# A fused attention and feed-forward kernel: transposed copies of context and weights as inputs, the transposes on chip taken out, and another order on every queue

### What is the reference?

```python
# x, ctx: (16, 256, 512) float32; W1: (2048, 512); W2: (512, 2048)
def xattn(q, k, v):                       # 8 heads over the sequence axis, 32 rows each
    qh, kh, vh = (a.reshape(16 * 8, 32, 512) for a in (q, k, v))
    sm = softmax(einsum('bdm,bdn->bmn', qh, kh) / sqrt(32), axis=-1)
    return einsum('bmn,bcn->bcm', sm, vh).reshape(16, 256, 512)

def act_quant(x):                         # per token, to 127 levels
    scale = 127 / clip(max(abs(x), -1), 1e-5)
    return clip(round(x * scale), -128, 127) / scale

def weight_quant(w):                      # one scale for the matrix, to -1, 0, 1
    scale = 1 / clip(mean(abs(w)), 1e-5)
    return clip(round(w * scale), -1, 1) / scale

def bitlinear(x, w):
    return einsum('bsd,fd->bsf', act_quant(x), weight_quant(w))

x = x + xattn(layernorm(x), ctx, ctx)
x = x + bitlinear(silu(bitlinear(layernorm(x), W1)), W2)
```

### What was edited?

The host hands over, besides x and the context, a copy of the context with the contraction on the partitions (values_t) and both weight matrices transposed. A tile's values are loaded by DMA straight into vt; the transposes of context and weights, and the copies after them, are gone. A weight quarter is quantised and then converted to float16 in place by ScalarE; both matrices pass through the late buffer, W2's quarter after W1's has been converted, and no longer through the probabilities. The one large fill with -1 becomes four smaller ones of 32-bit words. PLAN and ORDER are new on every engine, and the DMA queue of SyncE now follows them too. The core of the diff:

```diff
+EARLY = 2
+MINUS_ONES = unpack("f", pack("HH", 0xBC00, 0xBC00))[0]
...
-    vt=[-7],
-    vt_evac=[-8],
...
+    values=[13, 17, 19, 19],
+    sums=[-2, 2, 4, 4, 6, 6, 6, 6],
...
+    load=[-56],
+    load_v=[11],
+    stack_qh=[-30],
+    stack_kh=[-30],
+    stack_ql=[-28],
+    stack_kl=[-31],
+    xr=[10],
+    crow=[-2],
+    store=[46],
...
 WEIGHTS = dict(
-    abs=[-25, -23, -17, -16, -15, -9, -6, -2],
-    sum=[-14, 1],
-    quantise=[-14, -12, -11, -4, 2, 5, 9, 15],
-    groups=[-13, -12, -12, -7, -4, -3, -2, -1, 5, 8, 11, 13, 15, 17, 21, 23],
+    load=[-46, -43, -40, -35, -23, -20, -19, -19],
+    rows=[-36, -35, -12, -9],
+    abs=[-32, -25, -24, -24, -14, -9, -9, -7],
+    sum=[-29, -7],
+    quantise=[-24, -23, -22, -21, -7, -6, -5, 4],
+    convert=[-23, -21, -16, -15, -4, -3, -1, 6],
 )
...
+ 'pe': ['key_norm', 'maxima', 'values', 'ct', 'xqt', 'first', 'denominators', 'second', 'ht'],
+ 'sp': ['xr', 'stack_kh', 'crow', 'stack_ql', 'store', 'stack_qh', 'load', 'stack_kl', 'load_v']}
...
-        wraw = [probs[:, :, :, :].rearrange("p c h m -> p (c h m)"), late[:, :]]
+        wraw = late[:, :]
...
+            def fetch(slot, off):
+                r = slot.ring(off)
+                t = slot.at(1, off, 0)
+                wait(sp, kl_done, slot, 1, off - RING, 1)
+                sp.dma_start(cs[:, r, :], ci_t[t, :, :, :]).then_inc(c_loaded[r], 16)
+                wait(sp, xn_done, slot, 1, off - RING, 1)
+                sp.dma_start(xs[:, r, :], xi_t[t, :, :, :]).then_inc(x_loaded[r], 16)
+
             def load(slot, off):
+                if slot.b + off >= EARLY:
+                    fetch(slot, off)
+
+            def load_values(slot, off):
+                k = slot.ring(off) % 2
+
+                wait(sp, pv_done, slot, NC, off - 2, NC)
+                sp.dma_start(vt[:, k, :, :], values_t[slot.at(1, off, 0), :, :, :]).then_inc(vt_loaded[k], 16)
+
+            def stack_rows(slot, off, part, done, dst, groups, stacked):
+                r, k = slot.ring(off), slot.ring(off) % 2
+
+                wait(sp, st_done, slot, UNITS, off - RING, UNITS)
+                wait(sp, done, slot, 1, off, 1)
+                for g in groups:
+                    sp.dma_start(dst[DH * g:DH * (g + 1), r, :, :], part[:, k, :]).then_inc(stacked[r], 16)
...
+            def weights_load(k, q):
+                part = slice(q * F, (q + 1) * F)
+                if k == 1:
+                    sp.wait_ge(w_conv, q + 1)
+                sp.dma_start(wraw[:, part], (w1t_in, w2t_in)[k][:, part]).then_inc(w_loaded[k][q], 16)
...
+            for t in range(EARLY):
+                fetch(Slot(t), 0)
...
-            def values_t_evac(slot, off):
-                wait(act, vt_done, slot, 1, off, 1)
-
-                wait(act, pv_done, slot, NC, off - 2, NC)
-                act.copy(vt[:, slot.ring(off) % 2, :, :], bank_a[:, :].rearrange("p (c t) -> p c t", t=P)).then_inc(vt_evac, 1)
...
+            def weights_convert(k, q):
+                act.wait_ge(w_step, WS * k + 6 + 2 * q)
+                dst = w1t[:, q:q + 1, :].rearrange("p c f -> p (c f)") if k == 0 else w2t[:, NC * q:NC * (q + 1), :].rearrange("p g d -> p (g d)")
+                act.activation(dst, low_half(wraw[:, q * F:(q + 1) * F]), ACT.Copy, bias=-OFFSET).then_inc(w_conv, 1)
...
-            dve.memset(ks[3 * DH:P, :, :, :], -1.0).then_inc(minus_ones, 1)
...
+            def weights_rows(k):
+
+                rows = ks[3 * DH:P, k, :, :].rearrange("p h m -> p (h m)").bitcast(f32)
+                dve.memset(rows, MINUS_ONES).then_inc(minus_ones, 1)
...
-                    wait(pe, vt_evac, slot, 1, off, 1)
+                    pe.wait_ge(vt_loaded[k], slot.half(off))
...
-                    last = pe.matmul(pv[DH * h:DH * (h + 1), :], vt[:, k, c, h:P:TH], probs[:, c, h, :],
+                    last = pe.matmul(pv[DH * h:DH * (h + 1), :], vt[:, k, c, DH * h:DH * (h + 1)], probs[:, c, h, :],
...
-            def values_transpose(slot, off):
-                r = slot.ring(off)
-                pe.wait_ge(c_loaded[r], slot.lap(off, 16))
-                bank_free(pe, BANK_A, slot, off, place("vt", 0))
-                for j in range(NC):
-                    last = pe.transpose(bank_a[:, j * P:(j + 1) * P], cs[:, r, j * P:(j + 1) * P], idf[:, :])
-                last.then_inc(vt_done, 1)
...
-            def weights_transpose(k, n):
-                q, g = divmod(n, 2)
-                bank = (bank_b, (dn, bank_b)[k])[n % 2]
-                if g == 0:
-                    pe.wait_ge(w_step, WS * k + 6 + 2 * q)
-
-                if k == 1:
-                    pe.wait_ge(w_evac, WG + n)
-                elif n >= 2:
-                    pe.wait_ge(w_evac, n - 1)
-                for j in range(2 * NC):
-
-                    at = (2 * n + j // NC) * D + j % NC * P if k == 0 else q * F + (WG * g + j) * P
-                    last = pe.transpose(bank[:, :].bitcast(f16)[:, j * P:(j + 1) * P], low_half(wraw[k][:, at:at + P]), idh[:, :])
-                last.then_inc(w_t, 1)
...
+    tiles = ctx_2048.reshape(TILES, P, NC, P)
...
+    for name, a in (("x", x), ("ctx", ctx_2048), ("values_t", tiles.transpose(0, 3, 2, 1)),
+                    ("w1", L0_ffn_W1.T.reshape(NC, P, F).transpose(1, 0, 2).reshape(P, NC * F)),
+                    ("w2", L0_ffn_W2.T.reshape(FG, P, D).transpose(1, 0, 2).reshape(P, FG * D))):
```

More of the change, by code:

```diff
@@ L3 @@
 from contextlib import ExitStack
+from struct import pack, unpack
 B, S, D = 16, 256, 512
@@ L37 @@
     key_squares=[-48],
-    key_norm=[-42],
+    key_norm=[-41],
     stats_x=[-40],
[L40 to L48, removed]
-    vt=[-7],
-    vt_evac=[-8],
[L51 to L56, removed]
-    invert=[19],
[L58 to L63, removed]
+    aggregate=[-39],
+    rstd=[-41],
+    xn=[-39],
+    key_scale=[-41],
+    kh=[-38],
+    qh=[-31],
+    kl=[-37],
+    ql=[-35],
+    maxima=[-22, -22, -21, -20, -20, -18, -17, -16, -15, -12, -11, -10, -10, -9, -8, -8],
+    ct=[-6],
+    ct_evac=[-6],
+    ct_low=[-6],
+    values=[13, 17, 19, 19],
+    sums=[-2, 2, 4, 4, 6, 6, 6, 6],
+    denominators=[17, 17],
+    invert=[19],
+    attend=[20],
+    residual=[11],
+    norm2=[21],
+    norm2b=[23],
+    rstd2=[17],
+    xn2=[17],
     absmax2=[25],
@@ L68 @@
     xqt_evac=[26],
[L69 to L81, removed]
+    first=[28, 28, 31, 32],
+    tanh=[28, 28, 31, 32],
+    gate=[29, 30, 32, 33],
+    hidden_max=[30, 31, 34, 35],
+    hidden_scale=[35],
+    hidden_quantise=[26, 26],
+    ht=[37, 39],
+    ht_evac=[37, 39],
+    second=[39, 40, 41, 42],
+    finish=[39],
+    max_read=[-22, -21, -21, -20, -20, -18, -18, -17, -13, -11, -11, -11, -10, -8, -7, -7],
+    key_scale_b=[-3],
+    moments=[-37],
     moments2=[24],
@@ L84 @@
     invert_b=[20],
-    invert_c=[21],
+    invert_c=[20],
     hidden_scale_b=[35],
     hidden_scale_c=[36],
-    hidden_scale_d=[37],
+    hidden_scale_d=[36],
     rescale=[42],
-    quantise_act=[35, 35],
-    key_rsqrt=[-44],
+    quantise_act=[35, 37],
+    key_rsqrt=[-46],
+    load=[-56],
[7 more added lines that the diff above has]
+    store=[46],
 )
 WEIGHTS = dict(
-    abs=[-25, -23, -17, -16, -15, -9, -6, -2],
-    sum=[-14, 1],
-    quantise=[-14, -12, -11, -4, 2, 5, 9, 15],
-    groups=[-13, -12, -12, -7, -4, -3, -2, -1, 5, 8, 11, 13, 15, 17, 21, 23],
-)
[L105 to L111, removed]
+    load=[-46, -43, -40, -35, -23, -20, -19, -19],
[4 more added lines that the diff above has]
+    convert=[-23, -21, -16, -15, -4, -3, -1, 6],
+)
+ORDER = {'pool': ['xn', 'residual', 'rstd', 'hidden_quantise', 'key_rsqrt', 'rstd2', 'ql', 'quantise', 'sums',
+          'xn2', 'finish'],
+ 'act': ['ht_evac', 'tanh', 'quantise_act', 'ct_evac', 'qh', 'kh', 'rescale', 'xqt_evac', 'key_squares'],
+ 'dve': ['hidden_scale_c', 'invert_b', 'scale2_b', 'gate', 'hidden_scale_d', 'key_scale_b', 'hidden_max',
+          'max_read', 'kl', 'norm2', 'moments2', 'invert_c', 'key_scale', 'hidden_scale', 'absmax2',
+          'moments', 'hidden_scale_b', 'norm2b', 'invert', 'stats_x', 'ct_low', 'attend', 'scale2',
           'aggregate'],
- 'pe': ['vt', 'ht', 'maxima', 'key_norm', 'xqt', 'ct', 'first', 'second', 'values', 'denominators']}
+ 'pe': ['key_norm', 'maxima', 'values', 'ct', 'xqt', 'first', 'denominators', 'second', 'ht'],
+ 'sp': ['xr', 'stack_kh', 'crow', 'stack_ql', 'store', 'stack_qh', 'load', 'stack_kl', 'load_v']}
 def due(u, step):
@@ L152, in wait, with build @@
         engine.wait_ge(sem, value)
-def build(nc, x, ctx_in, w1, w2, out):
+def build(nc, x, ctx_in, values_t, w1t_in, w2t_in, out):
     f32 = mybir.dt.float32
@@ L301, in build @@
         ct_low = sem("ct_low")
-        vt_done = sem("vt_done")
-        vt_evac = sem("vt_evac")
+        vt_loaded = [sem(f"vt_loaded{r}") for r in range(2)]
         st_done = sem("st_done")
@@ L324, in build @@
         WS = 12
-        WG = 2 * NC
         w_sum = sem("w_sum")
-        w_t = sem("w_t")
-        w_evac = sem("w_evac")
```

(95 more changed lines are left out.)

9 lines of the change are left out of this document (1 added, 8 removed).

### What does the profiler show before the change?

One profiled execution on the slowest core, in us unless ns is written; L12 is line 12 of the kernel. 1 busy time (PEld: TensorE's weight loads), 2 busy tenths in 40 slices (PEclk: granted clock), 3 DMA queues, 4 the chain that ended last, 5 costly groups with the idle time before them and its releaser, 6 DMA issues.

```text
span 824.6 us, 14367 instructions
## 1 busy us (share of the span) xinstructions
PE 746.7 (91%) x4580; PEld 310.1 (38%) x4580; DVE 727.6 (88%) x1593; ACT 651.2 (79%) x1057; POOL 618.5 (75%) x619
## 2 busy tenths in 40 slices
PE   0567899999999999999999999999999999999984
PEld 0233343333344434433344444444334444334331
DVE  4888799999999999999999999999999999998542
ACT  4586788888888878888878888888888888788853
POOL 2126687788788788888779788888778988886761
PEclk9988899999999999999999999999999999999998
DMA  8940323332222433443222334333222233230000
GB/s 240 332 90 28 75 55 91 90 90 73 72 53 77 90 91 91 90 91 90 60 52 72 91 91 90 91 89 92 74 74 50 76 91 91 64 66 27 27 14 25
DMA packets 50890, 68.31 MB, mean 83 GB/s; under 512 B 7296, under 2 KB 31872, under 8 KB 50304
## 3 DMA queue, kind: packets, MB, share of 16 engines
q1 hardware_dynamic: 50816, 67.40, 31.3%
HBM read 33.55 MB, written 8.39 MB: 51 GB/s over the span
## 4 chain that ended last, share of the span: by engine, by line
PE 57%; DVE 30%; issue 5%; ACT 4%; POOL 2%; DMA 1%; SPq 1%; POOLq 0%; DVEq 0%; ACTq 0%
PE bank_b L909 13%; PE mxp L868 10%; DVE mx L699 10%; PE st L858 8%; PE pv L878 7%; PE bank_b L946 5%; DVE late L768 5%; DVE hmx L773 4%; PE dn L889 3%; PE bank_a L946 3%; DVE kl L693 3%; PE bank_a L899 2%; PE bank_a L917 2%; ACT late L603 2%; DVE att L724 1%
## 5 line engine op out<-in xcount | busy, mean ns | idle before, releaser
L545 ACT ACTIVATE probs<-st,sm 128x512 f32<-128x512 f32 x512 | 339.1, 684 | 77.3 <-PE st L858 65.3
L699 DVE TENSOR_REDUCE mx<-mxp 128x1 f32<-128x512 f32 x512 | 336.2, 679 | 25.2 <-PE mxp L868 22.7
L475 POOL TENSOR_TENSOR sums<-probs 128x512 f32<-128x512 f32 x256 | 332.8, 1311 | 23.7 <-ACT probs L545 22.9
L868 PE MATMUL mxp<-ks,qs 96*128 96x512 f16 x512 | 191.7, 395 | 25.4 <-DVE mx L699 13.3
L858 PE MATMUL st<-qs,ks 98*128 98x512 f16 x512 | 194.2, 388 | 3.0 <-ACT probs L545 3.0
L909 PE MATMUL bank_b<-w2t,late 128*128 128x512 f16 x512 | 133.0, 383 | 3.0 <-ACT late L572 3.0
L878 PE MATMUL pv<-probs,vt 128*32 128x512 f32 x1024 | 132.5, 612 | 0.0
L509 POOL TENSOR_SCALAR late<-late,sm 128x512 f32<-128x512 f32 x64 | 44.2, 692 | 84.8 <-DVE sm L799 84.8
L858 PEld LDWEIGHTS st<-qs,ks 98*128 98x128 f16 x512 | 50.2, 98 | 131.5 <-issue 49.5
L773 DVE TENSOR_REDUCE hmx<-late 128x1 f32<-128x512 f32 x128 | 83.6, 675 | 0.0
L868 PEld LDWEIGHTS mxp<-ks,qs 96*128 96x128 f16 x512 | 49.4, 100 | 80.7 <-DVE mx L699 53.1
(11 more groups left out here) (91 smaller groups left out, 992.3 us busy)
## 6 DMA issues: line engine op xcount, KB each, us to landing
xs<-x SPq DMA_DIRECT2D x32, 256.0 KB, 3.1
cs<-ctx SPq DMA_DIRECT2D x32, 256.0 KB, 3.6
qs<-qh SPq DMA_DIRECT2D x64, 128.0 KB, 3.5
ks<-kh SPq DMA_DIRECT2D x64, 128.0 KB, 3.5
xr<-x SPq DMA_DIRECT2D x32, 256.0 KB, 3.3
out<-late SPq DMA_DIRECT2D x32, 256.0 KB, 2.0
probs<-w SPq DMA_DIRECT2D x4, 1024.0 KB, 8.3
qs<-ql SPq DMA_DIRECT2D x32, 128.0 KB, 3.6
```

Source lines behind the costliest of these rows:

```text
L475: pool.tensor_tensor(sums[:, pair, h, :], probs[:, 2 * pair, h, :], probs[:, 2 * pair + 1, h, :], ALU.add).then_inc(sum_done, 1)
L545: act.activation(probs[:, c, h, :], st[u % 2][:, :], ACT.Exp, scale=sm1[:, r, ESC:ESC + 1]).then_inc(exp_done, 1)
L699: dve.reduce_max(mx[:, slot.ring(off), NC * h + c:NC * h + c + 1], mxp[m % 2][:, :], axis=AX.X).then_inc(max_done, 1)
L868: pe.matmul(mxp[m % 2][:, :], qs[0:3 * DH, r, h, c * P:(c + 1) * P], ks[0:3 * DH, r, h, :], start=True, stop=True).then_inc(mx_done, 1)
```

### What were the times without the change?

| what | value |
| --- | --- |
| time, median of 3 runs (lowest to highest) | 826.45 us (818.04 to 830.33) |
| the profiled execution's own time, its span | 826.45 us, 824.6 us |
| mean granted TensorE clock | 0.983 |
| busy: TensorE, VectorE, ScalarE, GpSimd | 91%, 88%, 79%, 75% |
| chain of waits: TensorE, VectorE, issue, ScalarE | 57%, 30%, 5%, 4% |
| a context tile's load, issue to landing (cs<-ctx) | 3.6 us |
| all DMA queues, share of 16 engines | 31.3% (hardware_dynamic) |

### What was predicted before the run?

The prediction took TensorE to bound the steady part, with VectorE close behind. From 826 us it took 15 off the steady part, 10 off the ramp and nothing off the drain: 801 us, within 784 to 822.

### What happened to the run time?

Change in run time: -1.9%.

Over 12 runs each the changed kernel takes 804.65 us (802.45 to 805.85), the kernel before 820.45 us (814.34 to 833.61). The ratio is 0.981, 95% interval 0.978 to 0.984. The changed kernel is 15.8 us faster, and it also varies far less: its runs lie within 3.4 us, those of the kernel before within 19 us. The profiled executions took 803.82 us (span 802.0) and 826.45 us (span 824.6).

The account below looks back on a forecast made before the run.

Parts of the forecast that it names:

- The transposes' term: Steady part, per tile: removing four context transposes takes 0.64 us (20.6 / 32) off TensorE.
- The steady tile: Time per tile between residual adds: 22.8 us falls to 22.3, a gain of 0.5 us, about 15 us over 31 tiles.
- The ramp's term: Until the first residual add at 88.9 us: 10 us off, for the 6.9 us VectorE fill and the weight transposes.
- TensorE as the bound: Steady part: TensorE bounds at about 22.15 us per tile, VectorE close behind at 21.5; after the change both about level.
- two level engines that wait for each other: Steady part: TensorE and VectorE, level at about 21.5 us, both lose a little handing PSUM buffers over; tile taken as 22.3.
- The drain: After the last residual add: about 29 us, with nothing taken off.
- The rival: Steady part: TensorE waits 1.5 us per tile for the values' load, adding 27 us, about 843 us; slower by over 2%: 0.10.
- the class to which the prediction gave 0.22: Whole kernel: time within 2% of the kernel before, chance 0.22.
- the one to which it gave 0.68: Whole kernel: faster than the kernel before by over 2%, chance 0.68.

### Why the prediction had the right direction and too large a gain

The main cause of the measured outcome is the one that was forecast: TensorE bounds the steady part, and the four transposes of the context per tile are gone from it. With these transposes put back into the changed kernel, its steady tile took 22.67 us instead of 22.25 and the whole 817.9 us instead of 804.65; taken out of the kernel before alone, with its order kept, they brought it from 827.6 to 816.7. A second cause, not much smaller, was not foreseen: in the old order one VectorE instruction per tile collided with GpSimd on the chain of the tile, and the new order moved it off. The new order and weight path without the first cause brought 9.7 us (827.6 to 817.9), the collision taken out alone 5.0 us on another chip (818.7 to 813.7). The prediction's 801 us lay 3.7 us below the measured 804.65, and that it came so near is in part luck: its sum took 15 us off the steady part and 10 off the ramp, the traces show 22.2 off the steady part and 0.2 off the ramp, and its base of 826.45 us was 6 us above the median of twelve runs.

- **The transposes' term was too large.** The prediction took 0.64 us per tile, the busy time of all these transposes by the number of tiles. In the records a multiplication overlaps the next ones: with the transposes put back, the four begin at 207.78 us and the next multiplication at 208.22, so TensorE is held 0.44 us, while their records cover 0.60. The tile fell by 0.42 us. The page "Perfetto Trace Analysis" of the Trainium skill, in "Identifying the Most-Contended Engine", says that TensorE's busy share does not measure well how close a kernel is to the roofline, because pipelined instructions look smaller in the trace. Here the busy time misleads too, but the other way: it makes these transposes look larger, 0.64 us against 0.44.
- **The steady tile fell by more all the same.** Foreseen were 22.8 to 22.3 us; the two traces show 22.80 to 22.08. In the kernel before, the VectorE instruction that makes the key's low part (kl) took 0.74 us or 1.85 us, and in the tiles with the long one, 15 of the 28 ahead of the drain in that trace, the tile took 23.4 to 23.7 us instead of 22.3 to 22.8. Where it is long, it waits for a GpSimd add that starts within 0.03 us of it, the scale of the hidden rows comes late, and TensorE waits for it (in a long tile of the kernel with the old order and without the context's transposes, 0.65 us). With that instruction reading one SBUF input instead of two (SBUF is the on-chip memory; the subtraction is left out), the kernel before had tiles of 22.5 to 22.8 us only, from the third one to the drain. From first to last residual add (an add per tile; the first ends the ramp) the profiled executions go from 706.7 us to 694.9 with the collision taken away, to 696.0 with the new order and weight path and the transposes still there, and to 684.5 with those gone too. Apart from the collision the new order gives no gain per tile (22.67 us with the transposes, where the old order without the collision takes 22.56). How much the collision costs differs between executions of the kernel before: in runs on one chip 5.0 us (818.7 to 813.7), in the two profiled executions 11.8 us. The mean tile of 22.8 us, from which the prediction started, hid that there were two kinds.
- **The ramp's term failed.** The prediction took 10 us off the ramp, for a fill of 6.9 us on VectorE and the weight transposes on TensorE. The first residual add moved from 88.9 us to 88.7; single traces of one ramp differ by up to some 4 us (86.0 to 90.1 with the new weight path), so that a small gain would not show, but one of 10 us would. What the ramp waits for is VectorE, from the first quantising instruction on: with half of the quantising instructions left out, the first residual add came at 79.0 us and the whole took 795.6 us. VectorE is busy 66.1 of the 80 us from 20 to 100 us before and 67.5 after; the weights' quantisation stays its work. The weight transposes were TensorE's, in a stretch in which it had time (busy 54.9 of the 80 us before, 49.4 after). The fill lay earlier, at 2.5 to 9.4 us, ahead of the load of W1's last rows; without it quantising starts at 25.2 us instead of 29.3, because W1's load and the sums of its absolute values take until 23.3. These 4 us are gone again by the first residual add, which follows 63.5 us later instead of 59.6; in the new order the exponentials begin 10 us later. With W2's load freed from waiting for W1's conversion, the first residual add came at 86.7 us and the whole took 803.85, so that wait does not set the ramp.
- **TensorE as the bound held.** VectorE shows 195.5 of 200 us busy after, which looks like a bound. But 0.85 us of each tile is kl waiting for GpSimd (1.59 us against 0.74); with that wait taken away VectorE fell to 191.4 of 200 us and the tile only from 22.25 to 22.13 us. TensorE is busy 196.2 of 200 us in the changed kernel, with the transposes put back and without, while the tile differs by their 0.42 us. The prediction allowed 0.14 us per tile for two level engines that wait for each other (0.64 less the 0.5 it took); the transposes' term was 0.22 us too large, so that its gain for them came out at 0.5 us against 0.42 by two errors that nearly cancel.
- **The drain** was put at no change: 29.0 and 28.8 us.
- **The rival did not come.** The prediction's way to a slower kernel was a load of the values that lands late in every tile (843 us); in the changed kernel it lands within 4.8 us, and the products with the values wait 0.0 us for it.
- **The base and the chances.** The sum started at 826.45 us, the median of three runs; twelve gave 820.45. Against that the gain of 15.8 us is a ratio of 0.981 (0.978 to 0.984), on the border of the 2%: its middle lies in the class to which the prediction gave 0.22, and the interval reaches into the one to which it gave 0.68. The predicted ratio was 801 / 826.45 = 0.969.

What stays open: the executions in which the kernel before took 833 or 814 us have no trace here, so that the number of long tiles explains their spread is an inference. It agrees with the narrow spread (813.0 to 815.8 us) once the collision is gone. What decides in a tile whether kl or the add is stretched, no run shows. Why the changed kernel needs 4 us more from its first quantising instruction to its first residual add was not tried by itself.

### What carries over to other kernels?

Before a steady part is divided into a mean per tile, look at the tiles one by one and at the shortest and the longest time of each instruction: an instruction with two times in one place can be a collision, as it was here, and a new order can take it off the chain or put it on. Take the cost of pipelined multiplications from the start of the first to the start of what follows, not from their busy time. Price the ramp by its own busiest engine, which here was another than the steady part's, and see what that engine itself waits for at the start.

### What did the runs show of the hardware?

A VectorE instruction with two inputs in SBUF (kl, the key's low part) and a GpSimd add with two inputs in SBUF hold each other up: of two that started within 0.03 us one is stretched, kl to 1.85 us instead of 0.74, or the add to 1.85 us instead of 1.27. The stretched kl ends 0.55 us after the add, wherever the add began: 0.03 us behind it (kl 1.85 us), 0.23 ahead of it (1.59, the changed kernel) or 0.66 ahead (1.16, the changed kernel with the context's transposes put back). The page "SBUF — State Buffer" of the Trainium skill, in "Who interferes with whom", says that a VectorE instruction with two SBUF inputs contends with a GpSimd instruction that reads SBUF; the trace agrees with these numbers. It also says that the order of issue decides which of the two is blocked; the records here cannot show that, since kl's begins 0.03 us ahead of the add's both where kl is stretched and where the add is. The same section leaves the form of tensor_scalar that also writes its accumulator out of those that can enter the modes in which an instruction with one input contends: here it took 733 to 746 ns in all 32 tiles, in the old order and at the same place where the other form took up to 1,854, with GpSimd's add at 1.27 us beside it.

The wait shows as busy time of the engine that waits: VectorE was busy 97.8% of the steady part with it and 95.7% without.
